# Cross attention over 13 key tiles: where the matmuls of the values stand among the scores

**Profile.** One profiled execution on the slowest core, in us unless ns is written; L12 is line 12 of the kernel. 1 busy time (PEld: TensorE's weight loads), 2 busy tenths in 40 slices (PEclk: granted clock), 3 DMA queues, 4 the chain that ended last, 5 costly groups with the idle time before them and its releaser, 6 DMA issues. The chain is left out here.

```text
span 1488.6 us, 35201 instructions
## 1 busy us (share of the span) xinstructions
PE 1350.4 (91%) x14106; PEld 1111.3 (75%) x14106; DVE 963.5 (65%) x2488; ACT 817.7 (55%) x1493; POOL 648.4 (44%) x514
## 2 busy tenths in 40 slices
PE   4589999999999999999999977567979999999997
PEld 2478888888888888888888854235857777777775
DVE  4466665766676657666766522665876676676677
ACT  1047776667767766677677652345634444444443
POOL 1344333424333434243334001744137777777664
PEclk9789999999999999999999988798989999999999
DMA  2322332223223322332232124000010111101000
GB/s 72 108 61 71 89 79 60 71 76 93 60 71 78 90 60 71 76 86 67 71 77 76 36 67 176 1 1 1 1 57 9 49 57 57 57 1 58 1 0 29
DMA packets 69761, 86.48 MB, mean 58 GB/s; under 512 B 18800, under 2 KB 57312, under 8 KB 68192
## 3 DMA queue, kind: packets, MB, share of 16 engines
q1 hardware_dynamic: 69600, 84.25, 20.2%
HBM read 54.85 MB, written 3.15 MB: 39 GB/s over the span
## 5 line engine op out<-in xcount | busy, mean ns | idle before, releaser
L502 ACT ACTIVATE pT<-ps,mcols 128x512 f32<-128x512 f32 (+1 forms) x416 | 311.6, 775 | 111.5 <-PE ps L439 73.2
L558 POOL TENSOR_TENSOR cL<-ctx,cH 128x512 fp32r<-128x512 f32 (+1 forms) x64 | 122.1, 1908 | 512.5 <-ACT cH L463 429.9
L521 DVE CUSTOM_DVE_ANT_0 ps<-ps,mneg 128x512 f32<-128x512 f32 (+1 forms) x384 | 235.1, 644 | 55.4 <-PE ps L406 51.4
L514 DVE TENSOR_TENSOR kHL<-ps,kHL 64x512 fp32r<-64x512 f32 (+2 forms) x256 | 146.6, 573 | 167.1 <-ACT kHL L476 162.7
L438 PE MATMUL ps<-qh,kHL 128*128 128x256 f32 (+1 forms) x832 | 219.1, 286 | 0.0
L439 PE MATMUL ps<-q,k 128*128 128x256 f32 (+1 forms) x832 | 214.6, 281 | 0.0
L1408 ACT ACTIVATE f_part<-f_psU,f_gate 128x256 f32<-128x256 f32 x256 | 107.3, 471 | 162.3 <-PE f_psU L1526 162.3
L406 PE MATMUL ps<-kHL,qh 128*128 128x512 f32 (+2 forms) x512 | 181.3, 384 | 10.9 <-POOL qh L581 5.0
L1367 POOL TENSOR_TENSOR f_acc<-f_acc,f_part 128x512 f32<-128x512 f32 x128 | 165.3, 1291 | 31.4 <-ACT f_part L1408 31.2
L476 ACT ACTIVATE kHL<-ps 64x512 fp32r<-64x512 f32 (+2 forms) x256 | 127.3, 497 | 70.8 <-PE ps L393 66.3
L1425 DVE SCALAR_TENSOR_TENSOR f_vh<-f_psV,f_gate,f_vh 128x128 f32<-128x128 f32 x448 | 155.0, 346 | 7.4 <-PE f_psV L1498 0.5
(11 more groups left out here) (207 smaller groups left out, 2928.6 us busy)
## 6 DMA issues: line engine op xcount, KB each, us to landing
k<-kHL SPq DMA_DIRECT2D x192, 128.0 KB, 2.4
ctx<-in_ctxT SPq DMA_DIRECT2D x32, 512.0 KB, 4.2
vraw<-in_vw SPq DMA_DIRECT2D x8, 1024.0 KB, 5.2
oraw<-in_ow SPq DMA_DIRECT2D x8, 1024.0 KB, 7.2
ctx<-in_ctxT SPq DMA_DIRECT2D x16, 321.0 KB, 3.5
ctx<-in_ctxT SPq DMA_DIRECT2D x16, 256.0 KB, 4.0
m<-in_mask SPq DMA_DIRECT2D x16, 200.1 KB, 3.9
q_store<-qD SPq DMA_DIRECT2D x1, 2048.0 KB, 6.4
```

Source lines behind the costliest of these rows:

```text
L502: act.activation(pT[0:kw, g % PTR, c], psS[0:kw, u % 3, :], ACT.Exp, bias=s["mcols"][0:kw, 1, t, b:b + 1], scale=s["mcols"][0:kw, 0, t, b: ...
L514: v.tensor_tensor(kHL[par][other, 2 * i + g, k0:k0 + w], bank(n)[rows, 0:w], kHL[par][rows, 2 * i + g, k0:k0 + w].bitcast(F32), ALU.subtra ...
L521: v.tensor_tensor_reduce(bank(n)[:, 0:w], bank(n)[:, 0:w], bias, 1.0, -3e38, ALU.add, ALU.max, mx[:, par, i, c:c + 1]).then_inc(maxed, 1)
```

**Old kernel.**

| what | value |
| --- | --- |
| median of three runs | 1493.34 us |
| profiled execution, its own time | 1490.38 us |
| its span | 1488.6 us |
| PE matmuls, busy | 1350.4 us (91%) |
| VectorE (DVE), busy | 963.5 us (65%) |
| ScalarE (ACT), busy | 817.7 us (55%) |
| PE busy in 140 to 840 us, inside the cross attention | 687.04 of 700 us |
| ACT and DVE busy in the same stretch | 488.52 and 469.51 us |
| granted clock of PE in that stretch | 1.00 |
| values, `pe_values`: matmuls | 6656, busy 133.4 us |

**Computes.**

```python
x = x + xattn(ctx_1024, layernorm(x), mask, Wq, Wk, Wv, Wo, rel_bias)   # here
x = x + attn(layernorm(x), W_attn, W_proj)
x = x + ffn(layernorm(x), ...)

def xattn(src, dst, mask, ...):      # src (16, 1601, 256), dst (16, 64, 256), 16 heads of 16
    q, k, v = heads(dst @ Wq.T), heads(src @ Wk.T), heads(src @ Wv.T)
    scores = where(mask, einsum("bqhd,bkhd->bhqk", q, k) + bias, -1e9)
    return merge(softmax(scores) @ v) @ Wo.T
```

**Patch.** The values no longer stand in the middle of the next slot. In slots with an even tile number they stand ahead of the scores, two tiles together; the last tile, number 12, comes alone ahead of tile 0 of the next batch. Odd slots have none. The ring of exponential buffers has four places instead of three.

```diff
-    PTR, QR, K2R, LEAD = 3, 3, 3, 2
+    PTR, QR, K2R, LEAD = 4, 3, 3, 2
...
+    def values_in(g):
+        t = g % NKT
+        return [n for n in ((g - 1,) if t == 0 else (g - 2, g - 1) if t % 2 == 0 else ()) if is_slot(n)]
...
             for g in range(FIRST, LAST + 1):
                 first, half = (len(slots[g]) + 3) // 4, (len(slots[g]) + 1) // 2
+                for n in values_in(g):
+                    pe_values(pe, n)
                 if is_slot(g):
                     pe_scores(pe, g, 0)
...
                 for use in slots[g][first:half]:
                     pe_use(pe, use)
-                if is_slot(g - 1):
-                    pe_values(pe, g - 1)
                 for use in slots[g][half:]:
                     pe_use(pe, use)
```

**Estimate beforehand.** The prediction took PE time to bound the cross attention: 26 us saved by fewer turns and the vanished copy wait, less 15 us for nearer exponentials and denser uses, net 11 us saved, giving 1482 us, range 1465 to 1501.

**After the run.** Run time went up by 2.1%.

The time rose from 1491.84 to 1523.85 us (medians of four runs each), a ratio of 1.0214 with a 95% interval of 1.0195 to 1.0234. Ahead of time 1482 us stood, in a range of 1465 to 1501. The profiled execution spans 1522.6 us where it was 1488.6 us.

A forecast was written before the change was run, and what follows sets the result against it.

The forecast's parts named there:

- nearer exponentials: Values at the head follow their exponential sooner: 5 us for the last tile, 0.1 us for each of 96 pairs, 10 us.
- PE sets the pace: Cross attention: the matmul engine PE, busy 687 of 700 us from 140 to 840, is the bound.
- fewer turns save 18 us: Switching between matmul kinds costs PE 0.19 us per block of values; 13 blocks per batch become 7, saving 96 turns.
- The wait for the copy of the outputs vanishes: First key tile's values move from slot 1 to slot 2, so PE's 7.9 us wait for VectorE's copy oT goes.
- denser uses: Odd slots, without values: evicting their more closely packed uses was included in the 10 us allowed for the 96 pairs.
- tile 12: Last key tile of each batch: second half of its values waits 0.35 us for the exponential, 5 us over 16 batches.
- Only PE time counts: Cross attention: ScalarE and VectorE have about a third of the time free, so only PE time was counted.
- The rival with late exponentials at most even slots: ScalarE, evicting keys between exponentials, late by some 0.35 us over 112 blocks: costs 39 us, 1506 us; slower had chance 0.28.

**Why the prediction was wrong.**

The main cause: the values were moved out of the middle of the slot, where their matmuls had filled PE's time while ScalarE copied and VectorE subtracted freshly projected keys, and while VectorE finished the row maximum. The nearer exponentials, which the prediction counted, are a part of the loss. With the pairs kept in the middle of the same slots the kernel took 1464.07 us, at the head 1523.85 us: 59.8 us for the place alone.

These 59.8 us come off in three steps from run to run. With the pairs one slot later, so that the values wait for no exponential, the kernel took 1503.54 us (20.3 us less). With the products for the row maximum reading old keys in addition, those of the batch before, 1480.25 us (23.3 us less). The rest to 1464.07 us is 16.2 us; it is not tried by itself, but the trace has 14.5 us of waits ahead of the shift (matmuls once per batch that need the finished maximum) in the one and none listed in the other.

The steps are not quite pure. One slot later the waits for fresh keys grew from 17.2 to 26.6 us, so 20.3 us is what is left after that. Old keys took 8 to 10 us from the kernel before as well. The kernel before had medians from 1491.84 to 1494.51 us in the three series, so a difference between series holds to some 3 us. The traces agree on the order: from PE's first shift to its last pass 769.3 us in the changed kernel, 757.6 with the pairs one slot later, 732.1 with old keys in addition, 717.4 with the pairs in the middle, which makes steps of 11.7, 25.5 and 14.7 us. Another 5.7 us of the first step lie behind the last shift (34.6 against 28.8 us up to the last values): there the last batch has hardly any uses (work for the next batch) between its scores and values, and the values at the head wait 11 times for an exponential, those one slot later never.

Point by point:

- **PE sets the pace, and fewer turns save 18 us.** Right. With the pairs in the middle the values' matmuls were busy 114.7 us instead of 133.4, which is 18.7 us less, and 28.4 us came off, where 26 were expected of the turns and the copy of the outputs together. The fourth exponential buffer was not tried by itself. The Trainium skill, "TensorEngine Tiling (Array Packing)", under Key Properties, says that a change of tiling mode drains TensorE. No run here changed the mode alone, so whether that is the cost of a turn stays open.
- **The wait for the copy of the outputs vanishes.** Half missed: 4.2 of 7.9 us stayed in the changed kernel, where the values of tile 0 come at the head of slot 2 and slot 1 has none. With the pairs in the middle of slot 2 or one slot later it was gone.
- **Nearer exponentials and denser uses cost 15 us in all.** Here the sum failed. Moving the pairs one slot later, away from their exponentials, gave 20.3 us back, against 15 us allowed. The place was another: not tile 12, where the values at 521.82 came after a product that had itself waited past the end of the exponential (521.73), but tile 1, where they waited 0.74 us, and the last batch. The denser uses in odd slots were not a cost by themselves, as the fastest kernel has them too. What had no term was the work of ScalarE and VectorE that the values had hidden: in the changed kernel PE waited 17.2 us ahead of the products for the maximum, where no such wait was listed before, and 14.4 us ahead of the shift, where it was 5.9 us.
- **"Only PE time counts."** This step failed with it. PE's own time was counted, and idle moments were expected at the values alone. That PE was busy 687 of 700 us hung on the place of the values: with the pairs at the head it was 654 us, in the middle 692. The rival with late exponentials at most even slots, 112 blocks and 1506 us, had the right side but one of three causes; from 140 to 980 us the values' matmuls waited 25 times for an exponential, once in each of 14 batches and 11 times at the end.

The Trainium skill, "Perfetto Trace Analysis", under Optimization Strategy, says that a gap that repeats on the engine that should be saturated can mean too little SBUF or PSUM for the next tile, as with too few buffers. Here the repeated gap of 0.73 us is a chain of three engines: the product starts 0.10 us after the subtraction ends. With the same four banks, other work on PE left 0.19 us of it, and with old keys in the changed kernel none was listed from 119 to 905 us.

**What to carry to other kernels.**

When a block of work moves on the engine that sets the pace, look at what ran on the other engines beneath it, and which of its neighbours read those results: the block may have been the cover of a latency. Take the gain of grouping and the cost of the new place apart, since here pairs in the old place took 1464.07 us and at the head 1523.85 us. PE's busy share of 98% (687 of 700 us) said that its order was well covered, not that the order was free to change.

**What was not expected of the hardware.**

A wait for two engines in a row can stand in the list without a releaser: the 17.2 us put down to "issue" were the way of fresh keys, seen in the timelines of ScalarE and VectorE, and they went when the products read old keys. And values at the head, with four buffers of exponentials and ScalarE busy 475.68 of 700 us, still waited up to 0.74 us for it: here an engine a third idle was late for single results.

From the windows of the changed kernel and of the one with the pairs in the middle, 140 to 840 us: busy us of PE, weight loads, VectorE, ScalarE and GpSimd, then PE's granted clock, the DMA share and GB/s:

```profile
140.00:840.00 700.00, 654.13 (x9452) 579.50 (x9451) 450.47 (x1216) 475.68 (x752) 255.15 (x166) 1.00 0.29 72
```

```profile
140.00:840.00 700.00, 692.31 (x10218) 622.42 (x10220) 476.91 (x1280) 505.77 (x803) 256.73 (x166) 1.00 0.30 75
```

The granted clock of this stretch is 1.00, the higher of its two levels (2.4 GHz), in both and in the kernel before, so the clock has no part in the loss there.
